# Second attention of a two-layer Flamingo block: another order of the engines' work in a group, routing begun among the last additions of the first attention, first keys made ahead

### Which function is being tuned?

```
for l in (0, 1):
    x = x + tanh(g_xattn[l]) * xattn_l(layernorm(x), ctx)
    x = x + tanh(g_ffn[l]) * ffn_l(layernorm(x))

# ffn_0: 64 experts, top 8 of 4 groups, gathered rows, scatter-add, plus a shared MLP
scores = sigmoid(x @ router_weight.T); sc = scores + e_bias     # routing per token
topk_idx = top_k(mask(sc, top 4 of 8 groups), 8)[1]

# xattn_1: 16 heads of 16, 48 main and 16 DCA keys, both normed per head
q = _ln((x @ Wq + bq).reshape(b, s1, H, HD), qn_w, qn_b)
k = _ln(kv[..., :HD], kn_w, kn_b)             # k_dca the same, from y_dca
ctx = _attn(q, k, v) + _attn(q, k_dca, v_dca)
return ctx @ Wo + bo
```

### What does the change do?

Routing: its scratch tiles move from `soft` to the space of `acc_rows`, VectorE begins `route(0)` right after the last softmax division of the first attention, without waiting for the other engines, and the last two residual additions of that attention stand inside `route(0)`. First keys: GpSimd makes the head mask and clears `ctx1T` before the experts instead of after the last scatter-add, the wait of VectorE for all scatter-adds goes, and keys of group 0 are projected, scaled and laid out apart from its queries. Group order: ScalarE does the first two exponentials ahead of `front`, and takes the fourth one earlier; TensorE projects the next keys after the first tile's transposes; VectorE puts the next group's projections behind more of the softmax, and `deviation` and both scalings behind the whole softmax; TensorE's contexts, transposes and outputs are shifted accordingly.

```diff
         dst_idx = sb("dst_idx", [P, E0], I32)
-        sigs = soft[:, 3, 512:1024].rearrange("p (b n) -> p b n", b=2)
-        keys2 = soft[:, 2, 0:512].rearrange("p (j h e) -> p j h e", j=G, h=2)
-        part = [soft[:, n // 4, (n % 4) * 256:(n % 4 + 1) * 256] for n in range(16)]
...
         acc_rows = sb("acc_rows", [P, 2, NA, G, DIM], scope=rows)
+        route_t = acc_rows[:].rearrange("p b n j d -> p (b n) (j d)")
+        sigs = route_t[:, 3, 512:1024].rearrange("p (b n) -> p b n", b=2)
+        keys2 = route_t[:, 2, 0:512].rearrange("p (j h e) -> p j h e", j=G, h=2)
+        part = [route_t[:, n // 4, (n % 4) * 256:(n % 4 + 1) * 256] for n in range(16)]
         keyT = sb("keyT", [P, T // 2], scope=rows)
...
-            pool.wait_ge(table_stored, 16 * (NG + 1))
...
-            def key_blocks(i):
-                pool.wait_ge(t_ring.free, T4 + TA * i + (TF - 2 if i is first_group else 2))
...
-            for n in range(NA):
-                pool.wait_ge(acc_added[n], 16 * 4 * NQ)
+            for e in ("pe", "act", "dve"):
+                pool.wait_ge(done1[e], 1)
             pool.memset(head_mask[:], 1.0).then_inc(mask_step, 1)
...
             pool.memset(ctx1T[:], 0.0).then_inc(mask_step, 1)
+            pool.wait_ge(table_stored, 16 * (NG + 1))
...
+            def key_blocks(i):
+                pool.wait_ge(t_ring.free, T4 + TA * i + (2 if i is first_group else 4))
...
             key_blocks(0)
...
             divide(G - 1, T_LAST + 2 * (G - 1))
-            residual(NG - 1, G - 2, one_bank=True)
-            residual(NG - 1, G - 1, one_bank=True)
-            dve.wait_ge(o_read, 2 + NT)
             dve.drain().then_inc(done1["dve"], 1)
...
             dve.wait_ge(zeroed, 16 * NA)
-            for e in done1.values():
-                dve.wait_ge(e, 1)
             ROUTE_CHAIN = NORMED_CHAIN + 24 + 2 * G
...
-                dve.wait_ge(t_ring.free, T2 + TRF + TR * i)
+                dve.wait_ge(t_ring.free, T2 - T_HEADS + TRF if i is first_group else T2 + TRF + TR * i)
                 if not last:
                     normed(i + 1, EPS0)
+                if i is first_group:
+                    residual(NG - 1, G - 2, one_bank=True)
...
                                          op1=ALU.mult).then_inc(rows_ready, 1)
+                if i is first_group:
+                    residual(NG - 1, G - 1, one_bank=True)
+                    dve.wait_ge(o_read, 2 + NT)
                 for j in range(G):
...
             ROUTE_BASE += 1
-            with dve.Fori(0, NG - 1) as i:
+            first_group = 0
+            route(first_group, False)
+            with dve.Fori(1, NG - 1) as i:
                 route(i, False)
...
-            def deviation(i):
-                dve.wait_ge(q1_squared, i + 1)
-                ch.add(dve.tensor_reduce(qk1_stat[:, 0, :], qk1_sq[:], AX.X, ALU.add))
-                ch.wait()
-                ch.add(dve.tensor_scalar(qk1_stat[:, 0, :], qk1_stat[:, 0, :], 1.0 / D1, EPS1, ALU.mult, ALU.add))
-                ch.wait()
-                inverse_root(qk1_stat[:, 1, :], qk1_stat[:, 0, :], QK)
+            def deviation(squared, lo=0, hi=QK):
+                dve.wait_ge(q1_squared, squared)
+                v = qk1_stat[:, 0, lo:hi]
+                ch.add(dve.tensor_reduce(v, qk1_sq[:, lo:hi, :], AX.X, ALU.add))
+                ch.wait()
+                ch.add(dve.tensor_scalar(v, v, 1.0 / D1, EPS1, ALU.mult, ALU.add))
+                ch.wait()
+                inverse_root(qk1_stat[:, 1, lo:hi], v, hi - lo)
...
-            FRONT_CHAIN = NORMED_CHAIN + 2 + ROOT_CHAIN
+            KEYS_CHAIN = 2 + ROOT_CHAIN
+            FRONT_CHAIN = NORMED_CHAIN + KEYS_CHAIN
...
                 soft2_back(i, 0)
+                soft2_front(i, 2)
+                soft2_back(i, 1)
                 if not last:
                     project_keys((i + 1) % 2)
-                soft2_front(i, 2)
-                if not last:
-                    project_queries()
-                soft2_back(i, 1)
-                if last:
+                else:
                     split_weights(0)
...
                 soft2_back(i, 2)
-                attention_out(i, 0)
-                if not last:
-                    deviation(i + 1)
-                    scale_keys()
+                if not last:
+                    project_queries()
                 else:
...
                 if not last:
+                    deviation(i + 3)
+                attention_out(i, 0)
+                if not last:
+                    scale_keys()
                     scale_queries()
...
                 attention_out(i, 1)
-                if last:
+                if not last:
+                    row_stats(norm)
+                    row_roots(EPS0)
+                else:
                     split_weights(3)
+                attention_out(i, 2)
+                if not last:
+                    row_apply(norm)
+                else:
                     split_weights(4)
-                else:
-                    row_stats(norm)
-                if not last:
-                    row_roots(EPS0)
-                attention_out(i, 2)
-                if not last:
-                    row_apply(norm)
                 attention_out(i, 3)
...
             ch.at(ATT_BASE - 1)
-            for n in range(NA):
-                dve.wait_ge(acc_added[n], 16 * 4 * NQ)
             dve.wait_ge(w3_loaded, 16 * W3)
...
             project_keys(0)
+            deviation(1, G * H1, QK)
+            scale_keys()
             add_up(0)
...
             project_queries()
-            deviation(0)
-            scale_keys()
+            deviation(2, 0, G * H1)
             scale_queries()
...
             dve.wait_ge(acc_used, NA * NG)
-            assert ch.k == 1 + FRONT_CHAIN + NORMED_CHAIN
+            assert ch.k == 1 + FRONT_CHAIN + NORMED_CHAIN + KEYS_CHAIN
+            ATT_BASE += KEYS_CHAIN
             with dve.Fori(0, NG - 2) as i:
...
-            def front(i):
+            def front(i, alone=False):
...
                 ins.then_inc(t_ring.free, 1)
+                if not alone:
+                    tokens1_in()
+            def tokens1_in():
                 for c in range(C):
...
-            def squares(i):
-                act.wait_ge(q_ring.free, Q4 + QA * (i + 1))
-                act.activation(qk1_sq[:], qk1[:], ACT.Square).then_inc(q1_squared, 1)
+            def squares(i, lo=0, hi=QK):
+                act.wait_ge(q_ring.free, Q4 + QA * i + (QA if lo == 0 else 2))
+                act.activation(qk1_sq[:, lo:hi, :], qk1[:, lo:hi, :], ACT.Square).then_inc(q1_squared, 1)
...
                 tr.at(T4 + TF, TA, i)
-                if not last:
-                    front(i + 1)
                 def exponential(j):
...
                 exponential(1)
-                if last:
+                if not last:
+                    front(i + 1)
+                else:
                     mixture_front()
...
                     round_weights(0)
+                exponential(3)
+                if last:
+                    round_weights(1)
                 attn_out(1)
                 context_out(0)
-                context_out(1)
                 if not last:
...
                 else:
-                    round_weights(1)
-                exponential(3)
-                if last:
                     round_weights(2)
                 attn_out(2)
+                context_out(1)
+                attn_out(3)
                 context_out(2)
...
                     keys1_in()
+                    queries1_in()
                 else:
                     round_weights(3)
+                context_out(3)
+                if last:
                     round_weights(4)
-                attn_out(3)
-                context_out(3)
-                if not last:
-                    queries1_in()
                 if not last:
...
             tr.at(T4)
-            front(0)
-            squares(0)
+            front(0, True)
+            squares(0, G * H1, QK)
             keys1_in()
+            tokens1_in()
+            squares(0, 0, G * H1)
             queries1_in()
...
                 pe.wait_ge(q_ring.free, Q2 + QR * (i + 1))
+                if i is first_group:
+                    pe.wait_ge(o_read, 2 + NT)
                 for j in range(G):
...
-            with pe.Fori(0, NG - 1) as i:
+            first_group = 0
+            route(first_group, False)
+            with pe.Fori(1, NG - 1) as i:
                 route(i, False)
...
                     tr.evacuated(pe)
+                    projections(i)
+            def projections(i):
+                if i is not first_group:
+                    tr.evacuated(pe, 5)
                 for swapped in range(2):
...
                     mm.then_inc(q_ring.full, 1)
-                if i is first_group:
-                    transpose_xn(2 * NG + i)
...
                 if not last:
+                    projections(i + 1)
                     project_queries()
...
```

(46 more changed lines are left out.)

### What does the profiler show before the change?

One profiled execution on the slowest core, in us unless ns is written; L12 is line 12 of the kernel. 1 busy time (PEld: TensorE's weight loads), 2 busy tenths in 40 slices (PEclk: granted clock), 3 DMA queues, 4 the chain that ended last, 5 costly groups with the idle time before them and its releaser, 6 DMA issues. The chain is left out here.

```text
span 1274.8 us, 16545 instructions
## 1 busy us (share of the span) xinstructions
PE 959.2 (75%) x5499; PEld 797.2 (63%) x5499; DVE 725.5 (57%) x1684; ACT 434.6 (34%) x810; POOL 284.5 (22%) x225
## 2 busy tenths in 40 slices
PE   5989989989976530567676446676586899999998
PEld 3867867858755420456565323343454899999898
DVE  7266667586576889322223259767866644444443
ACT  4564455364542310111111004344253332322331
POOL 0423304214100000578888701101100000000000
PEclk9998999999987665787878768778677899989999
DMA  8004000000000032488878561000000000000000
GB/s 279 4 1 142 2 1 1 1 1 1 1 1 21 21 97 60 114 176 171 179 168 180 82 247 60 1 3 1 0 1 1 1 1 18 1 17 0 16 1 17
DMA packets 58944, 66.47 MB, mean 52 GB/s; under 512 B 5069, under 2 KB 55687, under 8 KB 58119
## 3 DMA queue, kind: packets, MB, share of 16 engines
q1 hardware_dynamic: 45236, 46.45, 11.5%
q0 software_dynamic: 12288, 18.88, 8.4%
q10 hardware_dynamic: 1363, 0.37, 0.1%
HBM read 48.13 MB, written 17.56 MB: 52 GB/s over the span
## 5 line engine op out<-in xcount | busy, mean ns | idle before, releaser
L2016 PE MATMUL bank<-gu_hi,xnT_split 128*128 128x352 f32 x640 | 163.8, 329 | 4.0 <-DVE soft L1224 4.0
L485 POOL TENSOR_TENSOR q_lo<-soft,q_hi 128x512 fp32r<-128x512 f32 x64 | 93.2, 1457 | 237.8 <-ACT soft L1362 237.7
L2016 PEld LDWEIGHTS bank<-gu_hi,xnT_split 128*128 128x128 f32 x640 | 114.0, 191 | 4.9 <-DVE soft L1224 4.6
L496 POOL DMA_INDIRECT xg<-table,src_now x64 | 64.0, 1000 | 203.9 <-DVE src_now L951 184.7
L506 POOL DMA_INDIRECT acc<-y,dst_now x64 | 102.3, 1599 | 26.0 <-issue 19.6
L2016 PE MATMUL bank<-gu_lo,xnT_split 128*128 128x352 f32 x320 | 104.1, 325 | 0.0
L1224 DVE SCALAR_TENSOR_TENSOR soft<-sg,combine_w,bank 128x176 f32<-128x176 f32 x160 | 56.3, 394 | 69.9 <-PE bank L2016 64.3
L724 DVE COPY qT<-bank 128x512 f32<-128x512 f32 x64 | 44.2, 690 | 89.5 <-PE bank L1723 88.4
L971 DVE TENSOR_SCALAR y<-bank,xg 128x256 f32<-128x256 f32 x64 | 28.0, 479 | 102.2 <-PE bank L1843 96.8
L1567 ACT ACTIVATE sg<-bank 128x352 f32<-128x352 f32 x80 | 37.1, 465 | 126.2 <-PE bank L2016 120.4
L1830 PEld LDWEIGHTS bank<-xgT,w_gu 128*88 128x88 f32 x512 | 72.9, 187 | 6.7 <-issue 4.4
(11 more groups left out here) (273 smaller groups left out, 2251.8 us busy)
## 6 DMA issues: line engine op xcount, KB each, us to landing
w_gu<-in_L_ffn_w_gu SPq DMA_DIRECT2D x32, 352.0 KB
w_dn<-in_L_ffn_w_down SPq DMA_DIRECT2D x32, 176.0 KB
acc<-zeros SPq DMA_DIRECT2D x2, 2176.0 KB, 11.2
acc_rows<-acc SPq DMA_DIRECT2D x8, 512.0 KB, 4.9
gu<-in_L_gu SPq DMA_DIRECT2D x1, 3520.0 KB, 13.9
table<-xw SPq DMA_DIRECT2D x4, 640.0 KB
wo<-in_L_xattn_Wo SPq DMA_DIRECT2D x2, 1024.0 KB, 15.3
wq<-in_L_xattn_Wq SPq DMA_DIRECT2D x1, 2048.0 KB, 17.7
```

The source lines that it names most:

```text
L485: pool.tensor_tensor(q2_lo[:, h % 3, :], q2[h % 2], q2_hi[:, h % 3, :], ALU.subtract).then_inc(q2_split, 1)
L496: pool.indirect_dma_start(xg[:, q, e, :], None, table, bass.IndirectOffsetOnAxis(ap=src_now[:, q, e:e + 1], axis=0)).then_inc(xg_loaded[q] ...
L2016: mm = pe.matmul(b[:, 0:2 * F1], v[:, c, j * P:(j + 1) * P], w[:, c, p, o, :], start=(n == 0), stop=(n == len(terms) - 1))
```

### What were the times without the change?

| | before |
|---|---|
| median of 3 runs | 1276.44 us (1275.23 to 1278.02) |
| profiled execution, its time | 1276.61 us |
| its span | 1274.8 us |
| busy share TensorE / VectorE / ScalarE / GpSimd | 75% / 57% / 34% / 22% |

### What happened to the run time?

Change in run time: -3.6%.

The changed kernel takes 1229.73 us (median of 4 runs, 1228.78 to 1230.88) against 1275.97 us before: 46.2 us less, a ratio of 0.9636 (95% interval 0.9619 to 0.9652). Its profiled execution has a span of 1228.0 us, 46.8 us under the 1274.8 us of before.

What follows compares the result with a forecast made beforehand. No engine was taken as full; waits bounded the second attention's groups, with VectorE's own work, about 40 us, limiting gains. Savings of 27 + 2 + 7 + 5 = 41 us, less some for unseen waits, gave 1238 us, range 1228 to 1253.

Steps and rivals of the forecast that it cites:

- Routing: Before the first routing group: TensorE's 7.65 us idle for the first normed tokens nearly all goes, about 7 us.
- First keys: Before the second attention's first scores: value additions and a 2.66 us wait for key blocks leave the path; about 5 us.
- a cycle of waits: Second-attention groups: no engine full; period falls to about 45 us, 9 less in each of three groups, 27 us.
- The two idle stretches of VectorE: In a second-attention group: about 4.5 us each, before the first exponential and before an output addition ahead of the deviation.
- The key chain: In a second-attention group: scaled keys about 37 us after scores' start, key blocks done at 44 to 45, next scores right behind.
- waits that were not foreseen: Whole kernel: some unstated amount taken off the 41 us sum for waits not seen, giving 1238 us.
- The last group: End of the second attention: transposes taken earlier give perhaps 2 us.
- The way to the other side: Second-attention groups: TensorE delays the fourth softmax tile 15 us; period about 60 us, time 1282 us; chance of slower overall 0.03.

### Why was the prediction right?

**The main cause.** Most of the 46.2 us comes from the order inside a group of the second attention: with the old group order alone put back on all engines, the kernel took 37.4 us longer (1267.09 against 1229.73 us; 32.5 us between the profiled executions). And in it, most comes from two additions of VectorE. Each adds a tile's output to x and reads what TensorE makes after transposing a later softmax tile. Placed right behind the operation that finishes that tile, an addition leaves VectorE idle for TensorE's whole way from the transposes to the output, 3.55 and 4.39 us. With just these two additions moved back the kernel took 21.4 us longer (1251.08 us), and three of its four groups were 7 to 8 us longer. The new order puts other softmax and deviation work in between, and these waits, 6.7 to 7.9 us in each of three groups before, are at most 0.3 us now. What the rest of the new order gives, some 11 to 16 us by difference, was undone singly only for ScalarE's copies (2.3 us).

**What bounds a group.** The prediction held that no engine was full and that a group was a cycle of waits which a new weave would shorten from 54 to about 45 us, with VectorE's own 40 us as the floor. The groups became 46.3, 44.2 and 44.2 us long, with 39.1 us of VectorE work. That was right in mechanism and nearly in size: 27 us expected in three groups, 28.8 measured.

**The two idle stretches of VectorE.** The prediction named two in a group, of about 4.5 us each. The first, behind the first exponential, fell by 1.76 us (1.7 expected), but it was the cheaper one: with ScalarE's copies put ahead of the exponentials again the kernel took only 2.3 us longer. The second, before an output addition, has a smaller companion that the prediction did not name, 2.55 us before the next tile's addition; the two together went, and putting both additions behind their tiles cost 21.4 us, more than any other part that was undone alone.

**The key chain.** The prediction's walk-through of a group took 5.97 us for GpSimd's key blocks, as before, had them done 44 to 45 us after the scores' start, and put the next scores right behind them. The blocks took 4.04 us beside other VectorE work and were done after 42 us; the scores then waited 2 us more for the last output of TensorE. The two misses nearly cancel, so that the period of 44.2 us came out near 45 in part by luck.

**Routing.** About 7 us were expected from TensorE's empty stretch of 7.65 us. With the old start put back the kernel took 6.4 us longer. The size was right, but the price was read from the wrong engine. VectorE paces the routing: from the end of the first attention's outputs to the first gather it worked 110.1 of 127.4 us before and 100.9 of 118.4 us after. About 9 us of its work moved into its waits of 5.48 and 4.85 us for the last outputs, and the stretch became 9.0 us shorter (8.4 us against the kernel with the old start put back). TensorE's idle time went only ahead of the first group; 7.04 us of it stay ahead of the second. And 1.2 us were lost again from the first gather to the load of the sums (214.83 against 213.66 us), which wasn't in the sum. TensorE's granted clock behind the gap was 0.57 before and 0.82 after, but its mean over the whole stretch was 0.61 and 0.60, and no run prices it apart.

**First keys.** About 5 us were expected; the stretch from the load of the scattered sums to the first scores fell from 38.67 to 33.59 us, 5.1 us. In the traces 2.4 us of these lie ahead of the first addition of the sums (5.53 us behind the load instead of 7.96), and 1.8 us in the last wait before the scores (0.87 instead of 2.66 us). This part was not undone alone. With only the group order put back, 9.8 us against the kernel before were left, which fits 6.4 us of routing and the rest from the keys, but with an interval from 6.4 to 13.3 us it doesn't fix their size.

**Where the number was short.** 38 us were forecast, 46 came. Some 3 us had been taken off for waits that were not foreseen; the one that appeared, 2 us before the scores of a group, was made up for by the faster key blocks. The last group was put at 2 us and gave 3.9: there, too, an addition had stood behind a softmax tile, with 4.44 us of idle time before it, though the group was not undone alone. The three other groups gave 1.8 us more than reckoned, routing 0.8 us more, and 1.2 us of the two profiled executions' difference lay ahead of the changed code.

**The way to the other side.** The prediction's strongest reason for a slower kernel was a fourth softmax tile held up by 15 us a group, because TensorE does projections between two tiles' transposes. In the trace TensorE had been idle for 0.87 us when that tile came: it waited for VectorE, not the other way round.

### What carries over to other kernels?

On an engine that works in program order, look for an operation that reads the answer of another engine to the operation just before it. Its cost is the whole way there and back; put independent work between the two, and judge each such place by the wait in the trace, not by the length of the operation (0.48 us here, for waits of 3.5 to 4.6 us). When VectorE's waits are gone its own work is the next bound, here 39 of 44 us, and further reordering has, by estimate from these figures, at most the remaining 5 us a group to win. An engine's idle stretch, on the other hand, is worth closing only for what it does to the engine that sets the pace: TensorE's gap ahead of the first routing group paid because VectorE's 9 us of work began sooner.

### What did the runs show of the hardware?

TensorE's clock follows the order of work. Behind the empty stretch of 7.65 us the granted clock was 0.57 of the full 2.4 GHz on average, near the lower of its two levels, 1.2 GHz, and the router's 16 matmuls took 3.67 us. Without the stretch TensorE came from output matmuls at 1.00 (busy 5.16 of the 6.10 us ahead), had 0.82 on average in the products that followed, and the same 16 matmuls took 2.57 us. The Trainium skill (TensorE: Matmul & The Clock Gate, What's actually happening) has an idle engine fall to 1.2 GHz and a busy one return to 2.4 GHz; the trace agrees. In the groups, too, 0.75 became 0.85 with the new order, and was 0.75 again with the old (group 1 each time).

GpSimd's four key-block operations and VectorE slow each other, and which of them pays depends on the order. In group 1 of the changed kernel the four took 4.04 us in all, 1.01 us each, and VectorE's tiny operations beside them took 0.90 and 0.97 us instead of the usual 0.17:

```profile
841.07 4.04 POOL L548 TENSOR_TENSOR k_blocks<-k1T,head_mask 128x512 f32<-128x512 f32 x4 [40.11 <-ACT k1T L1467]
...
842.04 0.17 DVE L603 TENSOR_SCALAR var<-mv 128x4 f32<-128x4 f32 x1
842.24 0.90 DVE L573 TENSOR_SCALAR rstd<-var 128x4 int32<-128x4 int32 x1
843.18 0.97 DVE L575 TENSOR_SCALAR rstd<-rstd 128x4 int32<-128x4 int32 x1
```

With the old order the four stood beside VectorE's large products, took 5.97 us, and one pair of these products took 2.14 us instead of 1.29:

```profile
867.18 2.14 DVE L1066 TENSOR_TENSOR soft<-soft,small 128x768 f32<-128x768 f32 x2
```

The Trainium skill (SBUF — State Buffer, Who interferes with whom) says that the two engines share a port pair, which one of them holds for a whole instruction while the other is blocked. The trace agrees: VectorE's two slowed operations, of 0.90 and 0.97 us, take about as long as one of GpSimd's, 1.01 us.
